# A graph layer in one launch: biases without a product with ones, a mixing loop one tile ahead, unchained statistics, four dispatch tiles

**Trace summary.** One profiled execution on the slowest core, in us unless ns is written; L12 is line 12 of the kernel. 1 busy time (PEld: TensorE's weight loads), 2 busy tenths in 40 slices (PEclk: granted clock), 3 DMA queues, 4 the chain that ended last, 5 costly groups with the idle time before them and its releaser, 6 DMA issues. The chain is left out here.

```text
span 4766.8 us, 70409 instructions
## 1 busy us (share of the span) xinstructions
PE 2630.3 (55%) x15239; PEld 2054.5 (43%) x15239; DVE 3132.1 (66%) x7822; ACT 1928.3 (40%) x5940; POOL 2014.3 (42%) x2078
## 2 busy tenths in 40 slices
PE   0011067571466666666666666666652409999970
PEld 0011034330344444444444444444442409999970
DVE  7988777404566666666666666666656538888863
ACT  3000022220355555555555555555540107777750
POOL 0000000000677777777777777777740250000017
PEclk9965588555688877887778887778875559999995
DMA  2000000000445444445444444445473036666644
GB/s 68 0 0 0 10 25 28 2 0 0 148 132 132 130 130 132 133 132 132 128 133 133 133 132 130 130 132 132 133 79 133 30 114 206 211 214 220 210 148 149
DMA packets 249706, 520.33 MB, mean 109 GB/s; under 512 B 57729, under 2 KB 149302, under 8 KB 248000
## 3 DMA queue, kind: packets, MB, share of 16 engines
q0 software_dynamic: 100672, 281.18, 23.0%
q1 hardware_dynamic: 140254, 230.98, 14.7%
q10 hardware_dynamic: 8738, 7.71, 0.5%
HBM read 458.94 MB, written 59.85 MB: 109 GB/s over the span
## 5 line engine op out<-in xcount | busy, mean ns | idle before, releaser
L1041 POOL DMA_INDIRECT rows<-table,indices x1808 | 1764.0, 976 | 576.4 <-issue 543.7
L1242 PE MATMUL ps_sum<-rows,keys 128*128 128x265 f32 x3616 | 1098.2, 455 | 252.8 <-ACT rows L1069 248.3
L1242 PEld LDWEIGHTS ps_sum<-rows,keys 128*128 128x128 f32 x3616 | 772.4, 225 | 489.3 <-ACT rows L1069 216.2
L1069 ACT ACTIVATE rows<-rows 128x64 f32<-128x64 f32 x3616 | 908.2, 338 | 0.0
L909 POOL MEMSET acc<- 128x12740 f32 x1 | 10.7, 10714 | 1174.7 <-POOLq L477 1174.7
L1104 DVE TENSOR_TENSOR_SCAN ps_hr<-lane_breaks,ps_hr 16x512 f32<-16x512 f32 x113 | 137.5, 1217 | 492.8 <-PE ps_hr L1218 492.8
L1163 DVE SCALAR_TENSOR_TENSOR acc<-acc,scale,part 128x65 f32 x1808 | 398.4, 282 | 66.4 <-DVE part L1156 17.8
L1230 PE MATMUL ps_turned<-identb,in_row_t 128*128 128x128 bf16 x1808 | 225.5, 264 | 300.1 <-DVE rows L1127 219.2
L1065 ACT ACTIVATE keys<-ps_turned 128x512 f32<-128x512 bf16 x452 | 265.2, 587 | 240.9 <-PE ps_turned L1230 240.9
L1759 PE MATMUL ps_y<-w_parts,hid 128*128 128x256 f32 x2688 | 349.9, 287 | 2.9 <-DVE hid L1720 0.5
L1156 DVE TENSOR_TENSOR part<-ps_sum,scale 128x260 f32<-128x260 f32 x452 | 193.7, 429 | 226.5 <-issue 225.2
(11 more groups left out here) (330 smaller groups left out, 4160.8 us busy)
## 6 DMA issues: line engine op xcount, KB each, us to landing
acc<-in_L_ffn_W_dram SPq DMA_DIRECT2D x112, 1024.0 KB, 5.9
ranks<-ranks_kept SPq DMA_DIRECT2D x113, 512.0 KB
rows<-table,indices POOLq DMA_INDIRECT x1808
in_slots<-zero SPq DMA_DIRECT2D x8, 1792.0 KB, 19.1
acc<-in_slots SPq DMA_DIRECT2D x56, 256.0 KB, 4.8
out_slots<-acc POOLq DMA_DIRECT2D x56, 256.0 KB, 6.9
table<-acc ACTq DMA_DIRECT2D x49, 130.0 KB, 1.9
X<-in_x_dram SPq DMA_DIRECT2D x6, 1024.0 KB
```

What stands on the lines that cost most here:

```text
L1041: pool.indirect_dma_start(rows[:, u, t, 0:TW], None, table, bass.IndirectOffsetOnAxis(indices[:, u, t:t + 1], 0)).then_inc(S[f"gathered{u} ...
L1069: act.activation(heads[:, t, h, 0:HD], heads[:, t, h, 0:HD], ACT.Copy, scale=heads[:, t, h, HD:HP]).then_inc(S["last_messages_made"], 1)
L1242: ins = pe.matmul(ps_sum[:, g, 0:TW + HEADS + 1], in_row[:, g * GT + k, :], rows[:, u, g * GT + k, 0:TW + HEADS + 1], start=(k == 0), stop ...
```

**Old kernel.**

| | before |
|---|---|
| time, median of 2 runs | 4772.93 us (4772.86 to 4773.01) |
| the profiled execution's own time | 4768.52 us |
| its span | 4766.8 us |
| mean granted TensorE clock | 0.767 of full speed |
| busy TensorE, VectorE, ScalarE, GpSimd | 55%, 66%, 40%, 42% of the span |
| mixing loop, first to last product (L864) | 923.3 to 1096.1 us |
| statistics of the node block (L650), first to last start | 553.0 to 598.8 us |
| statistics of the router (L1370), first to last start | 3615.3 to 3659.1 us |
| router's products with ones (L1482), first to last start | 3665.5 to 3751.5 us |
| dispatch DMAs (L1531), first to last start | 3776.7 to 3905.2 us |

**Computes.**

```python
xn = layernorm(x)
# mixer: q softmax over the head's 32 features, k softmax over the nodes
context = einsum('bhdn,bhen->bhde', k, v)
out = einsum('bhde,bhdn->bhen', context, q)          # hidden 128
out = rmsnorm(out @ w_out + b_out, g_out) + xn
x = x + gnn(xn, W, a_l, a_r, src, dst) + out
# experts, on layernorm(x)
logits = xt @ Wr + br                                # 8 experts
top_p, top_idx = top_k(softmax(logits), 2)
xe = layernorm(xt) * ln_g[e] + ln_b[e]               # per chosen expert
y = gelu(xe @ W1[e] + b1[e]) @ W2[e] + b2[e]
x = x + layernorm(x) + sum(weights * y)
```

**Change tried.** Four edits. The mixer's bias is spread over 128 partitions by its DMA and a fourth part of it is added to each element of wc when wc is taken out of PSUM (a node's four heads each have queries that sum to one), and the router's bias is added by VectorE when the logits are taken out of PSUM; the two products with ones go. In the mixing loop the transpose and the copy of tile t+1 come ahead of the product of tile t, on TensorE and on ScalarE. The two loops of bn_stats are written out, each instruction counted on the chain's semaphore, with one wait after the last. The dispatch has four buffers for a tile where it had two, and a loop body of four tiles.

```diff
--- before.py
+++ after.py
@@ -555,7 +555,7 @@
                 (mem_k, v["mix_mem"][0].rearrange("h d m -> (h d) m")),
                 (mem_v, v["mix_mem"][1].rearrange("h d m -> (h d) m")),
                 (wout, v["mix_wout"]),
-                (bout[0:1, :], v["mix_bout"].rearrange("(a c) -> a c", a=1)),
+                (bout, v["mix_bout"].rearrange("(a c) -> a c", a=1).to_broadcast([P, D])),
                 (gout, v["mix_gout"].rearrange("(a c) -> a c", a=1).to_broadcast([P, D])),
             ):
                 act.dma_start(dst_, src_).then_inc(ld, 16)
@@ -619,12 +619,16 @@
             first_then_rest(act, NT // 2, kpair)
             ktile_exp(NT // 2, 0)
 
+            def keep_q(t, u):
+                act.wait_ge(S["q_t"], t + 1)
+                if not isinstance(t, int) or t > 1:
+                    act.wait_ge(S["mixed"], t - 1)
+                act.activation(qt[:, u, :], ps_t[u][:, 0, :], ACT.Copy).then_inc(S["q_t_kept"], 1)
+
             def mix_tile(i, u):
                 t = i * 2 + u
-                act.wait_ge(S["q_t"], t + 1)
-                if not isinstance(i, int) or i > 0:
-                    act.wait_ge(S["mixed"], t - 1)
-                act.activation(qt[:, u, :], ps_t[u][:, 0, :], ACT.Copy).then_inc(S["q_t_kept"], 1)
+                if not isinstance(t, int) or t + 1 < NT:
+                    keep_q(t + 1, 1 - u)
                 act.wait_ge(S["mixed"], t + 1)
                 act.activation(junk, ps_g[u][:, 0:D], ACT.Square, accum_out=n2[:, bass.ds(t, 1)]).then_inc(S["act_chain"], 1)
                 act.activation(qkv[:, bass.ds(t, 1), HID:HID + D].rearrange("p a c -> p (a c)"), ps_g[u][:, 0:D], ACT.Copy).then_inc(S["mix_kept"], 1)
@@ -634,6 +638,7 @@
                 mix_tile(i, 0)
                 mix_tile(i, 1)
 
+            keep_q(0, 0)
             first_then_rest(act, NT // 2, mix_pair)
             mix_tile(NT // 2, 0)
             act.wait_ge(S["mix_kept"], NT)
@@ -645,11 +650,10 @@
         @block.vector
         def _(dve):
             c = Chain(dve, S["dve_chain"])
-            with dve.Fori(0, NT) as t:
-                c.turn(t, 1)
-                c.link(dve.bn_stats(stats[:, bass.ds(t, 1), :].rearrange("p a c -> p (a c)"), X[:, bass.ds(t, 1), :].rearrange("p a c -> p (a c)")))
-            c.done(NT)
             c.straight()
+            for t in range(NT):
+                last = c.tick(dve.bn_stats(stats[:, t, :], X[:, t, :]))
+            c.need(last)
 
             c.link(dve.tensor_tensor(mean, stats[:, :, 1], stats[:, :, 4], ALU.add))
             c.link(dve.tensor_tensor(var, stats[:, :, 1], stats[:, :, 4], ALU.subtract))
@@ -762,7 +766,7 @@
             dve.wait_ge(S["context_t"], 1)
             c.publish(dve.tensor_copy(ctx_t, ps_m[:, 0:P]), S["context_t_kept"], 1)
             dve.wait_ge(S["wc_done"], 1)
-            c.publish(dve.tensor_copy(wc, ps_m[:, 0:D]), S["wc_kept"], 1)
+            c.publish(dve.scalar_tensor_tensor(wc, bout, 1.0 / MH, ps_m[:, 0:D], ALU.mult, ALU.add), S["wc_kept"], 1)
 
             def q_tile(i, u):
                 t = i * 2 + u
@@ -853,21 +857,26 @@
             pe.matmul(ps_m[:, 0:D], ctx_t, wout, start=True, stop=True).then_inc(S["wc_done"], 1)
             pe.wait_ge(S["wc_kept"], 1)
 
+            def turn_q(t, u):
+                if not isinstance(t, int) or t > 1:
+                    pe.wait_ge(S["q_t_kept"], t - 1)
+                pe.wait_ge(S["q_scaled"], t + 1)
+                pe.transpose(ps_t[u][:, 0, :], qs[:, u, :], ident[:]).then_inc(S["q_t"], 1)
+
             def mix_tile(i, u):
                 t = i * 2 + u
+                if not isinstance(t, int) or t + 1 < NT:
+                    turn_q(t + 1, 1 - u)
                 if not isinstance(i, int) or i > 0:
-                    pe.wait_ge(S["q_t_kept"], t - 1)
                     pe.wait_ge(S["mix_kept"], t - 1)
-                pe.wait_ge(S["q_scaled"], t + 1)
-                pe.transpose(ps_t[u][:, 0, :], qs[:, u, :], ident[:]).then_inc(S["q_t"], 1)
                 pe.wait_ge(S["q_t_kept"], t + 1)
-                pe.matmul(ps_g[u][:, 0:D], qt[:, u, :], wc, start=True, stop=False)
-                pe.matmul(ps_g[u][:, 0:D], ones[0:1, :], bout[0:1, :], start=False, stop=True).then_inc(S["mixed"], 1)
+                pe.matmul(ps_g[u][:, 0:D], qt[:, u, :], wc, start=True, stop=True).then_inc(S["mixed"], 1)
 
             def mix_pair(i):
                 mix_tile(i, 0)
                 mix_tile(i, 1)
 
+            turn_q(0, 0)
             first_then_rest(pe, NT // 2, mix_pair)
             mix_tile(NT // 2, 0)
 
@@ -1273,7 +1282,7 @@
             u_tile = sb(s2, "u_tile", [P, 2, D])
             ut = sb(s2, "ut", [P, 2, KC, P])
             wr_sb = sb(s2, "wr_sb", [P, KC, NE])
-            br_sb = sb(s2, "br_sb", [1, NE])
+            br_sb = sb(s2, "br_sb", [P, NE])
             prob, sel, sel2, rest, pos = (sb(s2, n, [P, NT, NE]) for n in ("prob", "sel", "sel2", "rest", "pos"))
             red = sb(s2, "red", [P, NT])
             order = sb(s2, "order", [P, NE])
@@ -1301,7 +1310,7 @@
             def _(sp):
                 ld = S["f_loaded"]
                 sp.dma_start(wr_sb[:], wr.rearrange("(k p) e -> p k e", p=P)).then_inc(ld, 16)
-                sp.dma_start(br_sb[:], br.rearrange("(a e) -> a e", a=1)).then_inc(ld, 16)
+                sp.dma_start(br_sb[:], br.rearrange("(a e) -> a e", a=1).to_broadcast([P, NE])).then_inc(ld, 16)
                 sp.dma_start(b2_all[:], b2.rearrange("e c -> (e c)").rearrange("(a c) -> a c", a=1).broadcast_to([P, NE * D])).then_inc(ld, 16)
                 sp.dma_start(gb_rows[:, 0, :], ln_g.rearrange("e (k p) -> (e k) p", p=P)).then_inc(ld, 16)
                 sp.dma_start(gb_rows[:, 1, :], ln_b.rearrange("e (k p) -> (e k) p", p=P)).then_inc(ld, 16)
@@ -1365,18 +1374,19 @@
                     dve.wait_ge(S["f_sigma"], n)
                     c.link(dve.reciprocal(rstd, sig[:]))
 
-                with dve.Fori(0, NT) as t:
-                    c.turn(t, 1)
-                    c.link(dve.bn_stats(stats[:, bass.ds(t, 1), :].rearrange("p a c -> p (a c)"), X[:, bass.ds(t, 1), :].rearrange("p a c -> p (a c)")))
-                c.done(NT)
                 c.straight()
+                for t in range(NT):
+                    last = c.tick(dve.bn_stats(stats[:, t, :], X[:, t, :]))
+                c.need(last)
                 moments(mean1[:], rstd1[:], 1)
                 c.link(dve.tensor_scalar(tri[:], iota_row[:], iota_p[:], None, ALU.is_gt))
                 c.done(1)
 
+                dve.wait_ge(S["f_loaded"], 96)
+
                 def keep_logits(t, u):
                     dve.wait_ge(S["logits_done"], t + 1)
-                    dve.tensor_scalar(prob[:, bass.ds(t, 1), :].rearrange("p a c -> p (a c)"), ps_l[u][:, 0:NE], 1.0, None, ALU.mult).then_inc(S["logits_kept"], 1)
+                    dve.tensor_tensor(prob[:, bass.ds(t, 1), :].rearrange("p a c -> p (a c)"), ps_l[u][:, 0:NE], br_sb[:], ALU.add).then_inc(S["logits_kept"], 1)
 
                 def tile(i, u):
                     t = i * 2 + u
@@ -1478,8 +1488,8 @@
                     if not isinstance(t, int) or t > 1:
                         pe.wait_ge(S["logits_kept"], t - 1)
                     for k in range(KC):
-                        pe.matmul(ps_l[u][:, 0:NE], ut[:, u, k, :], wr_sb[:, k, :], start=(k == 0), stop=False)
-                    pe.matmul(ps_l[u][:, 0:NE], ones[0:1, :], br_sb[:], start=False, stop=True).then_inc(S["logits_done"], 1)
+                        ins = pe.matmul(ps_l[u][:, 0:NE], ut[:, u, k, :], wr_sb[:, k, :], start=(k == 0), stop=(k == KC - 1))
+                    ins.then_inc(S["logits_done"], 1)
 
                 def pair(i):
                     tile(i, 0)
@@ -1494,19 +1504,26 @@
 
 
         with ExitStack() as s2:
-            u_tile = sb(s2, "d_u", [P, 2, D])
-            v_tile = sb(s2, "d_v", [P, 2, D])
-            slot_tile = sb(s2, "d_slot", [P, 2, 2], I32)
-            S = {n: sem(n) for n in ("d_normed", "d_ready", "dispatched0", "dispatched1")}
+            DB = 4
+            u_tile = sb(s2, "d_u", [P, DB, D])
+            v_tile = sb(s2, "d_v", [P, DB, D])
+            slot_tile = sb(s2, "d_slot", [P, DB, 2], I32)
+            S = {n: sem(n) for n in ["d_normed", "d_ready"] + [f"dispatched{u}" for u in range(DB)]}
             block = s2.enter_context(nc.Block())
+
+            def turns(engine, step):
+                def turn(i):
+                    for u in range(DB):
+                        step(i, u)
+                first_then_rest(engine, NT // DB, turn)
+                for u in range(NT % DB):
+                    step(NT // DB, u)
 
             @block.vector
             def _(dve):
                 def tile(i, u):
-                    t = i * 2 + u
+                    t = i * DB + u
                     tt = bass.ds(t, 1)
-                    if not isinstance(i, int) or i > 0:
-                        dve.wait_ge(S["d_ready"], t - 1)
```

(18 more changed lines are left out.)

**After the run.** The edit saved 3.3% of the run time.

The changed kernel takes 4617.18 us (median of 2 runs, 4616.77 to 4617.59) against 4772.93 us: a ratio of 0.9674, 95% interval 0.9632 to 0.9715, so 156 us less. In the two profiled executions the span fell from 4766.8 to 4615.8 us, by 151.0 us; the profiled execution of before was a little faster than its median.

| stage (start to start) | before, us | after, us | gained |
|---|---|---|---|
| node block up to the mixing loop, with its statistics | 370.3 | 343.1 | 27.2 |
| mixing loop, first to last product with wc | 172.8 | 50.9 | 121.9 |
| loop that adds the mixer to X (L791, after L795) | 76.2 | 86.1 | -9.9 |
| attention, first gather to the adding into X | 2384.7 | 2420.3 | -35.6 |
| adding into X to the router's loop, with its statistics | 64.3 | 35.5 | 28.8 |

The account below looks back on a forecast made before the run. The prediction took one chain to set the pace in each edited stage. Savings of 92 (mixing loop) + 48 (statistics) + 20 (router) + 0 (dispatch) = 160 us gave 4773 - 160 = 4613 us, range 4585 to 4650 us.

Parts of the forecast that it names:

- the mixing loop: Mixing loop: from 3.54 us a tile to 1.65 us, 81 us in all for 49 tiles, 92 us saved.
- the price of what is left: Mixing loop: the larger of TensorE (1.15 + about 0.45 us for the transpose) and ScalarE (about 1.3 us), 1.65 us a tile.
- The statistics: Two stages of 49 bn_stats: unchained, about 0.45 us each without the idle 0.5 us between them; 25 + 23 = 48 us saved.
- The router's loop: Router's loop, 1.78 us a tile: bias weight loads of 24.4 us go, VectorE's chain of about 1.4 us limits; 20 us saved.
- The dispatch: Dispatch: GpSimd starts an indirect DMA each 1.33 us and hardly waits for transfers, so four buffers bring 0 us.
- the strongest danger: Statistics: 98 written-out bn_stats wait over 2 us each for their code, ending at about 4830 us; slower by over 2%, chance 0.01.

**Why the prediction came out right, and which steps missed.**

The forecast was 4613 us from a gain of 160 us; measured were 4617 us and 156. The steps were not all right: the total came out so near because misses in both directions cancelled, which is luck. In the profiled executions the change gained 151.0 us: 121.9 in the mixing loop, 56.0 around the two loops of statistics, 12.6 in the router's loop, 4.5 in the dispatch and 1.5 elsewhere, less 45.5 us lost in two stages behind the first statistics.

The main cause of the gain, the mixing loop, was named rightly and sized too small. It was to save 92 us and saved 121.9 (172.8 to 50.9 us). With the product with ones removed alone the loop took 117.8 us, with the order one tile ahead alone 116.1 us: 55.0 and 56.7 us saved, 111.7 in sum. The step that missed is the price of what is left, which was put at 1.65 us a tile on TensorE (product 1.15, transpose 0.45). With the order one tile ahead alone, at a clock of 0.50, the transpose took 0.28 us and not 0.45, since the product starts while the transpose, 0.48 us long, is still running, and the product 0.99 us and not 1.15: 1.27 us a tile, 62 us for 49 (an estimate, from a kernel that still had the product with ones). ScalarE was to need 1.3 us a tile and needs 1.04 to 1.07. And the forecast kept the clock at 0.50, where it was 0.96 over the loop once both parts were in, so that ScalarE and no longer TensorE is the limit: that is the way from 62 to 51 us, and the 10 us by which the two parts together beat the sum of each alone.

What raised the clock stays open. In the kernel before and with either part alone TensorE was granted 0.50 through the whole loop. In the changed kernel the clock rose 3.7 us behind the first product, at 899.7 us, after 3 us (896 to 899 us) in which TensorE was busy for 2.99. But with the product with ones kept in the order one tile ahead it was busy for 94.00 of 94.00 us and stayed at 0.50. So the busy time of the profile's rows did not foretell the clock here.

The statistics were to take 0.45 us each once unchained. They took 0.33 us from start to start, since one instruction of 0.41 us begins before the last has ended: first to last start went from 45.8 to 15.7 us in the node block and from 43.8 to 15.7 us in the router. That is 58 us rather than 48; 27.2 of the first 30 reached the mixing loop.

The router's loop was to give 20 us and gave 12.6 (84.3 to 71.7 us). That VectorE would become the limit was right (TensorE now waits for it), its period was not: 1.49 us a tile and not 1.4. In this loop a pair of tiles took 1.35 and 1.69 us, the second with 0.38 us of idle time under "issue" where the loop turns.

The dispatch was to give nothing and gave 4.5 us (128.5 to 124.0 us). GpSimd's own work was indeed the limit, and it waited 0.6 us for transfers in all with four buffers against 0.3 with two. The rows put the gain into its time between DMAs, 34.0 to 28.9 us, with 4 tiles to a turn of the loop instead of 2. That was read, not tested apart.

What the forecast did not have at all are 45.5 us of losses in stages that the change does not touch: 9.9 us in the loop that adds the mixer to X and 35.6 us in the attention. It named as the strongest danger that VectorE would wait for its instructions to be fetched, but looked for it inside the written-out statistics, where there was none (0.6 us of idle time in front of all 49, one started each 0.33 us), and not in the loops behind them. Writing out the node block's statistics moves all later VectorE code by 42 instructions, up to the router, where the second such loop moves the rest again. The attention loop of VectorE, 372 records a turn, then gets nothing to do behind each jump back, as if its head had to be fetched again: a gap of 2.8 us instead of 0.23 at each of 35 jumps, with a packet of the instruction queue started inside each gap and 176 more packets of 8 KB in all. Adding 42 useless memsets in the same place to the kernel before gave the same gap (2.87 us) and made it 47 us slower (4818.4 us), of which 31.1 us lie in the attention, 9.9 in the loop that adds the mixer to X and about 4 in the memsets themselves; adding 86 to the changed kernel, so that the shift is 128 instructions, took the gap back to 0.21 us and gave 4572.15 us, 45 us below the changed kernel. Between the first and the last jump the instruction queue carried 174 packets in both kernels with the gap, one of them started inside every gap, and none in both kernels without it. That the packet is what the loop's head waited for is a reading of these times, not shown apart. A shift by 128 instructions, the distance of two packets late in the sort, gave the old times back; which others would do so is not settled, since only shifts by 42 and by 128 were tried.

How 92 us of gaps on VectorE become 36 us of time is only partly shown. GpSimd paces the stage, and all of it lies in its gathers: from the first to the last of 1808 their durations sum to 34.7 us more, with the time between them unchanged. The longest ones coincide with a small bf16 copy of VectorE: 276 gathers overlapped one before, at a mean 113 ns above the usual 946 ns, and 424 after, at 206 ns; 419 and 201 ns with the 42 memsets in the kernel before, 266 and 106 ns with the 86 in the changed one. The gathers beside a copy thus cost 31.2 us more than the usual time before and 87.5 us after; the others go the other way, from 22.4 to 0.9 us. So VectorE's work falls against the gathers otherwise in the slow placement. Whether it is the copy that lengthens a gather no run isolated: 416 of those 424 gathers also overlap the f32 product of 128x512 that VectorE starts 0.6 us before the copy, though beside that product without the copy a gather was a mean 3 ns longer (after) and 13 ns (before).

**What to carry to other kernels.**

When a loop is one closed circle over two engines, try taking a step out and running another a tile ahead each alone: here each paid by itself (55.0 and 56.7 us), and both together a little more than the sum. Price what is left by start-to-start distances, not by the durations, which overlapped here (a bn_stats of 0.41 us every 0.33 us). Writing out a loop also moves all code of that engine behind it, here by 42 instructions: after such a change compare the untouched long loops, the gap behind their jump back and the packets of the instruction queue, and try a shift by some instructions before judging the change. What a long loop loses by its new place can be more than the unrolling brings: here the attention lost 35.6 us, and writing out the node block's statistics brought the mixing loop 27.2 us.

**What the runs showed of the hardware.**

TensorE can be busy for 94 us without a gap, nearly half of it products over a single row of ones (1.15 of each 2.42 us), and be granted a clock of 0.50 throughout; in the same loop without that product it was granted 0.96 on average while it was busy 39.7 of 51 us. A useless 42 instructions on VectorE made the kernel before 1.0% slower (4818.4 us), and 86 made the changed kernel 1.0% faster (4572.15 against 4617.18 us). Even the loop that adds the mixer to X, 9 records a turn, paid: 0.217 us instead of 0.135 behind each jump, and 0.14 instead of 0.03 in front of it. Idle instructions asked for by the source left no record in the trace and did not change the time (ratio 1.0002).
